# A ternary feed-forward layer: short operations taken off VectorE, quantising two PSUM banks at a time, the last chunk's taps on VectorE

## The chip, the core and the metric

The kernel runs on one core of a Trainium2 chip. The metric is device microseconds of one execution, lower is better. TensorE multiplies matrices into PSUM, VectorE (DVE in the rows), ScalarE (ACT) and GpSimd (POOL) work on elements, SyncE (SP) starts the transfers. The engines run side by side, each through its own list in order, and wait for each other on semaphores. GpSimd doesn't touch PSUM here.

## The reference

Two layers of cross-attention and feed-forward over x of 32 sequences x 256 tokens x 256 features. Layer 0's feed-forward is a mixture of 16 experts, layer 1's is the one that is changed here:

```
def act_quant(x):
    scale = 127.0 / clip(max(abs(x), axis=-1), 1e-05)
    return clip(round(x * scale), -128, 127) / scale
def weight_quant(w):
    scale = 1.0 / clip(mean(abs(w)), 1e-05)
    return clip(round(w * scale), -1, 1) / scale
...
h = bit_linear(layernorm(x), w1)          # 256 -> 1024 features
h = depthwise_conv1d(h, conv_w, conv_b)   # 3 taps along the tokens of a sequence
x = x + tanh(g) * bit_linear(silu(h), w2) # 1024 -> 256 features
```

`bit_linear` is the product of `act_quant` of the activations with `weight_quant` of the weights, so each token needs two scales: one before w1, one before w2.

## The kernel before

x stays in SBUF through the whole kernel (64 tiles of 128 tokens). The stages follow each other: attention 0, routing and experts, attention 1, and from line 1566 on the feed-forward of layer 1. Only this last stage is touched.

A turn handles a pair of sequences, 512 tokens, four tiles; there are 16 turns (`TURNS`). Each engine runs `body(i, par)` for the turns through `pair_turns`, written out for the first two and last six and as a loop between. In one body an engine does pieces of several turns: the order inside the body is written by hand, and with the semaphores it is all that sets the order of the work. The steps of a turn, and who does them:

- `stat` (VectorE, L1626): mean and variance of four tiles; L1637 adds epsilon to the variance. `rsqrt` (GpSimd, L1837): the power -0.5. `centre` (GpSimd, L1843): x minus the mean, a half (one sequence) at a time.
- `token_max` (VectorE, L1641): maximum of the absolute values. `token_scales` (VectorE, L1647 to L1656): five operations on 128x4 values (product with the deviation, clamp and 1/127, back scale, reciprocal, product), all one after the other.
- `quant1` (ScalarE, L1784): scale and round by adding an offset, to fp16. `scaled` (GpSimd, L1851, L1854): offset away, back scale on.
- `turn_x` (TensorE, L1902): transposes a half into bank 0. `high` (ScalarE, L1791) and `low` (VectorE, L1660) split it in two parts for the fp32r product. Bank 0 holds one half at a time, so the second `turn_x` waits for the first `low`.
- `hidden` (TensorE, L1912): eight chunks of 128 hidden features, in banks 1 and 2 by turns. Chunk c needs the tap of chunk c - 2.
- The three taps: `taps` (ScalarE) writes the left tap to a buffer of its own (L1770) and the middle one with the bias to `cv` (L1771). `tap` (VectorE, L1665) adds the right one. `conv` (GpSimd, L1859) adds the left buffer. `silu` (ScalarE, L1777) takes two chunks at once, in place.
- `turn_g` (TensorE, L1922): transposes a half's hidden values into banks 4 to 7, two banks for each of two tiles. `largest` (VectorE, L1671): maximum in each bank. `scales` (VectorE, L1677 to L1682): four operations on 128x2 values. `quant2` (ScalarE, L1760): scale and round, one bank per instruction, four instructions for a half.
- `turn_q2` (TensorE, L1934), `copy_q2` (VectorE, L1686): transposes a quantised tile by bank 3. `second` (TensorE, L1942): product with w2 in bank 3. `residual` (VectorE, L1693): back scale and sum into x. SyncE then stores the half.

A short operation that needs the result of the one before it waits for that on a semaphore, on the same engine too. `wait_alone` (L199) puts a filler operation behind such a wait.

Of the kernel before, what the change touches and what calls it, by code (L numbers as in the profile page):

```python
# [27 lines left out]
P = 128  # L28
# [61 lines left out]
def build(nc, a, out):  # L90

    ctx = ExitStack()
    with ctx:
# [1484 lines left out]
        offset = fb("offset", [P, 1])  # L1578
        dxc = fb("dxc", [P, TPP, D])
        am, asc = (fb(n, [P, TPP]) for n in ("am", "asc"))  # L1580
# [6 lines left out]
        bm, bm1 = fb("bm", [P, TPB, 2]), fb("bm1", [P, TPB])  # L1587
        bsc, binv = ([fb(f"{n}{b}", [P, TPB]) for b in range(PAIR)] for n in ("bsc", "binv"))
# [36 lines left out]
        def _(dve):  # L1625
            def stat(i):  # L1626
                if not early(i, 1):
                    wait(dve, "centred", 2 * i)
                    wait(dve, ("rstd", FFN), i)
                for t in range(TPP):  # L1630
                    xt = x[:, bass.ds(TPP * i + t, 1), :].rearrange("p a b -> p (a b)")
                    dve.bn_stats(dst_[:, t, :], xt).then_inc(S(("bn", FFN)), 1)
                wait_alone(dve, ("bn", FFN), 4 * i + 4)
                for t in range(TPP):
                    dve.bn_aggr(dmv[:, t, :], dst_[:, t, :]).then_inc(S(("mv", FFN)), 1)
                wait(dve, ("mv", FFN), 4 * i + 4)
                dve.tensor_scalar(dvar[:], dmv[:, :, 1], EPS, None, ALU.add).then_inc(S(("var", FFN)), 1)  # L1637

            def token_max(i):
                wait(dve, "centred", 2 * i + 2)  # L1640
                dve.tensor_reduce(am[:], dxc[:], AX.X, ALU.max, apply_absolute_value=True).then_inc(S("am"), 1)  # L1641

            def token_scales(i, par):

                wait(dve, ("rstd", FFN), i + 1)
                wait(dve, "am", 4 * i + 1)
                dve.tensor_tensor(am[:], am[:], drstd[:], ALU.mult).then_inc(S("am"), 1)  # L1647
                wait(dve, "am", 4 * i + 2)
                dve.tensor_scalar(am[:], am[:], 1e-5, 1.0 / 127.0, ALU.max, ALU.mult).then_inc(S("am"), 1)
                wait(dve, "am", 4 * i + 3)  # L1650
                if not early(i, 2):
                    wait(dve, "xq", 2 * (i - 1))
                dve.tensor_scalar(ainv[par][:], am[:], wback[:, 0:1], None, ALU.mult)
                dve.reciprocal(asc[:], am[:]).then_inc(S("am"), 1)
                wait(dve, "am", 4 * i + 4)
                dve.tensor_tensor(asc[:], asc[:], drstd[:], ALU.mult).then_inc(S("asc"), 1)  # L1656
# [6 lines left out]
            def tap(i, par, c):  # L1663
                wait(dve, "mid", 8 * i + c + 1)
                dve.scalar_tensor_tensor(cv[par][:, c, :, 0:SEQ - 1], h_bank(c)[:, :, 1:SEQ], cw[:, c, 2:3],  # L1665
                                         cv[par][:, c, :, 0:SEQ - 1], ALU.mult, ALU.add).then_inc(S("tap"), 1)
# [7 lines left out]
            def scales(i, b):  # L1674
                n = 2 * i + b
                wait(dve, "bm", 4 * n + 4)
                dve.scalar_tensor_tensor(bm1[:], bm[:, :, 0], 1e-5, bm[:, :, 1], ALU.max, ALU.max).then_inc(S("bmax"), 1)  # L1677
                wait(dve, "bmax", 2 * n + 1)
                dve.tensor_scalar(bm1[:], bm1[:], 1.0 / 127.0, None, ALU.mult).then_inc(S("bmax"), 1)
                wait(dve, "bmax", 2 * n + 2)  # L1680
                dve.reciprocal(bsc[b][:], bm1[:]).then_inc(S("bsc"), 1)
                dve.tensor_scalar(binv[b][:], bm1[:], wback[:, 1:2], None, ALU.mult).then_inc(S("binv"), 1)  # L1682
# [15 lines left out]
            dve.memset(offset[:], OFF16)  # L1698
            dve.memset(left[:, :, :, 0:1], 0.0).then_inc(S("ffn_const"), 1)

            def body(i, par):
                if have(i + 1):
                    tap(i + 1, 1 - par, 5)
                if have(i + 4):
                    stat(i + 4)
                if have(i):
                    copy_q2(i, 0, 0)
                if have(i + 2):
                    low(i + 2, 0)
                if have(i + 1):  # L1710
                    tap(i + 1, 1 - par, 6)
                if have(i):
                    copy_q2(i, 0, 1)
# [4 lines left out]
                if have(i):  # L1718
                    largest(i, 1, 0)
                    largest(i, 1, 1)  # L1720
                    scales(i, 1)
                if have(i + 4):
                    token_max(i + 4)
                if have(i + 2):
                    tap(i + 2, par, 0)
                    tap(i + 2, par, 1)
                if have(i):
                    residual(i, 0)
                if have(i + 4):
                    token_scales(i + 4, par)  # L1730
                if have(i + 2):
                    tap(i + 2, par, 2)
                if have(i):
                    copy_q2(i, 1, 0)
                if have(i + 2):
                    tap(i + 2, par, 3)
# [3 lines left out]
                if have(i + 1):  # L1740
                    largest(i + 1, 0, 0)
                if have(i):
# [4 lines left out]
                if have(i + 2):  # L1747
                    tap(i + 2, par, 4)
                if have(i):
                    residual(i, 1)  # L1750
            pair_turns(dve, body, 4)

        @part("scalar")
        def _(act):
            def quant2(i, b, t):
                wait(act, "bsc", 2 * i + b + 1)
                if not early(i, 1):
                    wait(act, "q2T_mm", 4 * (i - 1) + 2 * b + t + 1)
                for h in range(2):
                    ins = act.activation(q2[b][:, t, 512 * h:512 * (h + 1)], g_bank(t, h)[:], ACT.Copy,  # L1760
                                         scale=bsc[b][:, t:t + 1], bias=OFF16)
                ins.then_inc(S("q2"), 1)

            def taps(i, par, c):
                wait(act, "h_mm", 8 * i + c + 1)
                if not early(i, 1):
                    wait(act, "conv", 8 * (i - 1) + c + 1)
                if c == 0 and not early(i, 2):
                    wait(act, "gT_mm", 4 * (i - 1))
                act.activation(left[:, c, :, 1:SEQ], h_bank(c)[:, :, 0:SEQ - 1], ACT.Copy, scale=cw[:, c, 0:1])  # L1770
# [3 lines left out]
            def silu(i, par, s_):  # L1774
                wait(act, "conv", 8 * i + 2 * s_ + 2)
# [19 lines left out]
            def body(i, par):  # L1795
                if have(i + 3):
                    quant1(i + 3, 0)
                if have(i):
                    quant2(i, 0, 0)
                    quant2(i, 0, 1)  # L1800
                if have(i + 1):
                    taps(i + 1, 1 - par, 6)
                if have(i + 2):
                    high(i + 2, 0)
                if have(i + 3):
                    quant1(i + 3, 1)
                if have(i + 1):
                    taps(i + 1, 1 - par, 7)
                if have(i + 2):
                    high(i + 2, 1)  # L1810
                if have(i + 1):
                    silu(i + 1, 1 - par, 1)
                    silu(i + 1, 1 - par, 2)
# [3 lines left out]
                if have(i):  # L1817
                    quant2(i, 1, 0)
                    quant2(i, 1, 1)
                if have(i + 2):  # L1820
                    taps(i + 2, par, 2)
                    taps(i + 2, par, 3)
                if have(i + 1):
                    silu(i + 1, 1 - par, 3)
                if have(i + 2):
                    silu(i + 2, par, 0)
                    taps(i + 2, par, 4)
                    taps(i + 2, par, 5)
# [3 lines left out]
        def _(pool):  # L1832
            def rsqrt(i):
                wait(pool, ("var", FFN), i + 1)
                if not early(i, 1):
                    wait(pool, "asc", i)
# [195 lines left out]
```

## Time and profile before

| | us |
|---|---|
| median of three runs (lowest, highest) | 1853.4 (1849.9, 1858.35) |
| the profiled execution | 1859.39 |
| its span, from the first to the last instruction | 1857.6 |
| feed-forward of layer 1, from the first instruction of its VectorE list to the end | 433.5 (1424.1 to 1857.6) |

The share of busy time on the page is a mean over all stages. For the last one, busy times by stretch of the span are to be read. A stretch from one turn's first `hidden` to the next turn's is one turn: the ten from 1541.3 to 1786.2 hold the loop. In a list of instructions in order of time, a start plus a duration is an end; consecutive instructions of an engine overlap by up to 0.1 us, so what one holds its engine is read from start to start.

### The profile page before, as it was taken

How to read it: one execution, taken by the hardware profiler on the slowest of the kernel's cores; microseconds unless marked ns; L12 is line 12 of the kernel's file. 1: busy time of each engine (PE TensorE's matmuls, PEld its weight loads, DVE VectorE, ACT ScalarE, POOL GpSimd, SP SyncE). 2: the span in 40 equal slices, each digit the busy share in tenths (PEclk: the TensorE clock that was granted, in tenths of full speed). 3: DMA queues.
4: the chain of work that ended last, by engine and by line, in shares of the span. 5: the costliest groups of instructions: out<-in, count | busy, mean ns of one | idle time of the engine just before them, and what ended most of it. 6: DMA issues, size and time to landing. Idle time of an engine off the chain costs nothing.

```text
span 1857.6 us, 45080 instructions
## 1 busy us (share of the span) xinstructions
PE 1602.5 (86%) x15095; PEld 1283.9 (69%) x15096; DVE 1325.1 (71%) x3243; ACT 1014.4 (55%) x1632; POOL 849.0 (46%) x1024
## 2 busy tenths in 40 slices
PE   5999999999749998999967999999994677787787
PEld 4677777777539897888855777777773466666665
DVE  3677777776497664555546787878774699999986
ACT  2565665665413332333323555555553688888895
POOL 2434334334127778000025556555631676766762
PEclk7999999999759999999986999999998699999998
DMA  5222222231004444555541111111100000000001
GB/s 172 59 64 59 69 73 58 62 86 43 1 24 151 162 146 126 157 157 158 158 126 49 43 53 49 40 44 49 52 12 1 0 18 24 23 17 22 23 24 35
DMA packets 123149, 125.02 MB, mean 67 GB/s; under 512 B 12096, under 2 KB 112448, under 8 KB 123072
## 3 DMA queue, kind: packets, MB, share of 16 engines
q1 hardware_dynamic: 110784, 90.42, 16.5%
q0 software_dynamic: 12288, 33.57, 5.6%
q8 instruction: 48, 0.79, 0.2%
q14 instruction: 29, 0.24, 0.0%
HBM read 61.03 MB, written 62.91 MB: 67 GB/s over the span
## 4 chain that ended last, share of the span: by engine, by line
PE 60%; ACT 13%; DVE 12%; POOL 8%; issue 6%; DMA 1%; SPq 0%; ACTq 0%; DVEq 0%; POOLq 0%
PE psum L515 7%; PE psum L1465 7%; PE psum L524 7%; POOL slot_x L1202 7%; PE psum L560 6%; ACT prob L715 5%; PE psum L464 5%; PE psum L537 3%; PE psum L451 3%; PE psum L1480 3%; PE psum L1912 3%; PE psum L482 3%; ACT q L1760 2%; PE psum L1446 2%; DVE cv L1665 2%
## 5 line engine op out<-in xcount | busy, mean ns | idle before, releaser
L715 ACT ACTIVATE prob<-psum 77x2048 f32<-77x2048 f32 x128 | 239.9, 1874 | 129.1 <-PE psum L515 129.1
L864 DVE TENSOR_REDUCE mx<-psum 128x8 f32<-128x616 f32 x256 | 204.4, 798 | 103.8 <-PE psum L482 100.8
L1859 POOL TENSOR_TENSOR cv<-cv,left 128x512 f32<-128x512 f32 x128 | 162.7, 1286 | 87.9 <-DVE cv L1665 87.9
L1202 POOL DMA_INDIRECT slot_x<-xb,slot x128 | 131.5, 1027 | 79.4 <-DVE xb L1250 41.0
L981 POOL TENSOR_TENSOR rstd<-var,half_neg 128x2 f32<-128x2 f32 x64 | 45.8, 715 | 266.3 <-DVE var L810 266.3
L998 POOL TENSOR_TENSOR kBh<-kTh,cst 128x308 fp32r<-128x308 f32 x128 | 87.0, 699 | 145.2 <-ACT kTh L682 64.4
L1465 PE MATMUL psum<-w_gu,xeT 128*128 x576 | 152.4, 387 | 0.0
L1912 PE MATMUL psum<-xqh,w1q 128*128 128x512 f32 x256 | 94.5, 452 | 56.0 <-DVE cv L1665 49.4
L1028 POOL DMA_INDIRECT yg<-slot_y,idx x128 | 126.7, 990 | 34.3 <-issue 34.2
L524 PE MATMUL psum<-prob,vt 77*32 77x256 f32 x2048 | 127.2, 390 | 5.5 <-ACT prob L715 4.1
L1540 DVE TENSOR_TENSOR he<-ge,psum 128x128 f32<-128x128 f32 x144 | 41.5, 288 | 122.4 <-ACT ge L1531 122.4
L1465 PEld LDWEIGHTS psum<-w_gu,xeT 128*128 128x128 f32 x576 | 107.3, 191 | 23.5 <-issue 10.3
L482 PE MATMUL psum<-kBh,qh 64*128 64x308 f32 x512 | 107.6, 417 | 16.2 <-DVE mx L864 10.9
L1531 ACT ACTIVATE ge<-psum 128x128 f32<-128x128 f32 x144 | 39.9, 277 | 142.7 <-PE psum L1465 142.7
L1770 ACT ACTIVATE left<-psum,cw 128x510 f32<-128x510 f32 x128 | 89.2, 697 | 49.4 <-PE psum L1912 44.0
L722 ACT ACTIVATE oR<-psum 128x512 f32<-128x512 f32 x128 | 76.4, 597 | 67.7 <-PE psum L524 67.7
L482 PEld LDWEIGHTS psum<-kBh,qh 64*128 64x128 f32 x512 | 49.2, 189 | 83.6 <-issue 58.1
L1665 DVE SCALAR_TENSOR_TENSOR cv<-psum,cw,cv 128x510 f32<-128x510 f32 x128 | 93.9, 742 | 15.8 <-ACT cv L1771 14.6
L1771 ACT ACTIVATE cv<-psum,cb,cw 128x512 f32<-128x512 f32 x128 | 101.0, 789 | 0.0
L977 POOL MEMSET mx<- 128x256 f32 x2 | 0.6, 313 | 219.1 <-DMA slot_y<-ye 219.1
L524 PEld LDWEIGHTS psum<-prob,vt 77*32 77x32 f32 x2048 | 60.9, 111 | 53.0 <-ACT prob L715 15.7
L1912 PEld LDWEIGHTS psum<-xqh,w1q 128*128 128x128 f32 x256 | 43.2, 200 | 76.3 <-DVE cv L1665 62.8
(236 smaller groups left out, 4813.7 us busy)
## 6 DMA issues: line engine op xcount, KB each, us to landing
slot_x<-zeros SPq DMA_DIRECT2D x32, 576.0 KB, 4.5
xe<-slot_x SPq DMA_DIRECT2D x144, 128.0 KB, 2.0
slot_y<-ye SPq DMA_DIRECT2D x144, 128.0 KB, 1.7
x<-in_x SPq DMA_DIRECT2D x32, 256.0 KB, 3.0
out<-x SPq DMA_DIRECT2D x32, 256.0 KB, 2.1
ctx<-in_ctxT SPq DMA_DIRECT2D x32, 154.0 KB
slot_x<-xb,slot POOLq DMA_INDIRECT x128, 2.4
w_dn<-in_We_down SPq DMA_DIRECT2D x2, 1024.0 KB, 6.0
```

What stands on the lines that cost most here:

```text
L482: mm = pe.matmul(pair[:, 512 * g:512 * g + 4 * CTX], qh[par][rows, hf, t * P:(t + 1) * P], kBh[par][rows, hf].rearrange("p s k -> p (s k)" ...
L515: mm = pe.matmul(banks[j][0:CTX, r * SEQ:(r + 1) * SEQ], w_, m_, start=n == 0, stop=n == 3)
L524: mm = pe.matmul(banks[r // 2][32 * c:32 * (c + 1), r % 2 * SEQ:(r % 2 + 1) * SEQ], vt[0:CTX, par, 4 * r + c, :], prob[0:CTX, 4 * r + c, : ...
L560: mm = pe.matmul(pj[:, t * D:(t + 1) * D], o_[:, k, t * P:(t + 1) * P], w_[:, 1, k, :], start=n == 0 and k == 0, stop=n == 2 and k == 1)
L715: act.activation(prob[0:CTX, HH * hf:HH * (hf + 1), :].rearrange("p h n -> p (h n)"), row_banks[0:CTX, :], ACT.Exp, scale=DK ** -0.5).then ...
L864: dve.tensor_reduce(mx[:, t, :].rearrange("p (g s r) -> p g s r", g=2, s=2)[:, :, :, 2 * hf:2 * hf + 2], pair.rearrange("p (g c) -> p g c" ...
L1028: pool.indirect_dma_start(yg[par][:, n, :], None, slot_y[:], bass.IndirectOffsetOnAxis(ap=idx[par][:, n:n + 1], axis=0)).then_inc(S(f"yg{p ...
L1202: pool.indirect_dma_start(slot_x[:], bass.IndirectOffsetOnAxis(ap=slot[:, k, TPB * i + t:TPB * i + t + 1], axis=0), xb[r][:, t, :], None). ...
L1465: mm = pe.matmul(bk(r % 2, 1)[:, 0:2 * INTER], xeT[r % 2][:, k, :], weights_of(w_gu[:, k], register), start=k == 0, stop=k == 1)
L1665: dve.scalar_tensor_tensor(cv[par][:, c, :, 0:SEQ - 1], h_bank(c)[:, :, 1:SEQ], cw[:, c, 2:3], cv[par][:, c, :, 0:SEQ - 1], ALU.mult, ALU. ...
L1859: pool.tensor_tensor(o, o, left[:, c, :, :].rearrange("p b n -> p (b n)"), ALU.add).then_inc(S("conv"), 1)
L1912: mm = pe.matmul(banks[1 + c % 2][:], w1q[:, k, c * P:(c + 1) * P], part_[:, k, :, :].rearrange("p b n -> p (b n)"), start=n == 0 and k == ...
```

## The change

- `token_scales` goes. The variance's epsilon, the product with the deviation, the clamp, the back scale and the product after the reciprocal become GpSimd operations on 128x4 values (`rsqrt`, `token_least`, `token_scale`); VectorE keeps the maximum (`token_max`) and the reciprocal (`over_scale`).
- `scales` becomes one maximum over three values (two banks and a column that holds 1e-5) and one reciprocal. The factor 127 goes to ScalarE (a 128x2 activation at the head of `quant2`, which then waits for it), the back scale to GpSimd (`scale_back`).
- `quant2` reads two banks in one instruction.
- For chunk 7 (`SIDES` = 7) ScalarE writes no left tap and GpSimd adds none: VectorE adds the right and then the left tap from PSUM.
- Each of the four lists is put in another order.

The core of the diff:

```diff
             def stat(i):
...
-                wait(dve, ("mv", FFN), 4 * i + 4)
-                dve.tensor_scalar(dvar[:], dmv[:, :, 1], EPS, None, ALU.add).then_inc(S(("var", FFN)), 1)
...
-            def token_scales(i, par):
...
+            def over_scale(i):
+                wait(dve, "least", 2 * i + 2)
+                dve.reciprocal(rcp[:], low_am[:]).then_inc(S("rcp"), 1)
...
             def tap(i, par, c):
                 wait(dve, "mid", 8 * i + c + 1)
...
+                if c < SIDES:
+                    after.then_inc(S("tap"), 1)
+                else:
+                    after.then_inc(S("side"), 1)
+                    wait(dve, "side", (HC - SIDES) * i + c - SIDES + 1)
+                    dve.scalar_tensor_tensor(cv[par][:, c, :, 1:SEQ], h_bank(c)[:, :, 0:SEQ - 1], cw[:, c, 0:1],
+                                             cv[par][:, c, :, 1:SEQ], ALU.mult, ALU.add).then_inc(S("tap"), 1)
...
             def scales(i, b):
...
+                dve.tensor_reduce(bm1[b][:], bm[:], AX.X, ALU.max).then_inc(S("bmax"), 1)
+                wait(dve, "bmax", n + 1)
+                dve.reciprocal(rmax[b][:], bm1[b][:]).then_inc(S("rmax"), 1)
...
             def quant2(i, b, t):
-                wait(act, "bsc", 2 * i + b + 1)
+                if t == 0:
+                    wait(act, "rmax", 2 * i + b + 1)
+                    act.activation(bsc[b][:], rmax[b][:], ACT.Copy, scale=127.0).then_inc(S("bsc"), 1)
+                    wait(act, "bsc", 2 * i + b + 1)
...
-                for h in range(2):
-                    ins = act.activation(q2[b][:, t, 512 * h:512 * (h + 1)], g_bank(t, h)[:], ACT.Copy,
-                                         scale=bsc[b][:, t:t + 1], bias=OFF16)
-                ins.then_inc(S("q2"), 1)
+                act.activation(q2[b][:, t, :], psum[:, (4 + 2 * t) * 512:(6 + 2 * t) * 512], ACT.Copy,
+                               scale=bsc[b][:, t:t + 1], bias=OFF16).then_inc(S("q2"), 1)
...
             def rsqrt(i):
+                wait(pool, ("mv", FFN), 4 * i + 4)
+                pool.tensor_tensor(dvar[:], dmv[:, :, 1], repeat(eps[:], [[0, TPP]]), ALU.add).then_inc(S(("var", FFN)), 1)
...
+            def token_least(i, par):
+                wait(pool, ("rstd", FFN), i + 1)
+                wait(pool, "am", i + 1)
+                pool.tensor_tensor(low_am[:], am[:], drstd[:], ALU.mult).then_inc(S("least"), 1)
+                wait_alone(pool, "least", 2 * i + 1)
+                pool.tensor_scalar(low_am[:], low_am[:], 1e-5, 1.0 / 127.0, ALU.max, ALU.mult).then_inc(S("least"), 1)
+                wait(pool, "least", 2 * i + 2)
+                pool.tensor_tensor(ainv[par][:], low_am[:], repeat(wback[:, 0:1], [[0, TPP]]), ALU.mult).then_inc(S("ainv"), 1)
+            def token_scale(i):
+                wait(pool, "rcp", i + 1)
...
+                pool.tensor_tensor(asc[:], rcp[:], drstd[:], ALU.mult).then_inc(S("asc"), 1)
...
+            def scale_back(i, b):
+                wait(pool, "bmax", 2 * i + b + 1)
...
+                pool.tensor_tensor(binv[b][:], bm1[b][:], repeat(wback127[:], [[0, TPB]]), ALU.mult).then_inc(S("binv"), 1)
```

The new order of one body; a number ahead of a name is the turn beside i, two numbers in brackets are half and tile (or bank), one is the chunk:

- VectorE: largest(1,0), +1 tap(5), largest(1,1), +1 tap(6), +2 low(0), scales(1), +1 tap(7), +2 low(1), +3 over_scale, residual(0), +4 stat, copy_q2(1,0), +1 largest(0,0), +2 tap(0), copy_q2(1,1), +1 largest(0,1), +1 scales(0), +2 tap(1), +2 tap(2), residual(1), +4 token_max, +1 copy_q2(0,0), +2 tap(3), +2 tap(4), +1 copy_q2(0,1)
- ScalarE: quant2(1,0), quant2(1,1), +1 silu(3), +3 quant1(0), +2 taps(0), +2 taps(1), +3 quant1(1), +2 taps(2), +1 quant2(0,0), +1 quant2(0,1), +2 taps(3), +2 taps(4), +2 silu(0), +2 taps(5), +2 taps(6), +2 silu(1), +3 high(0), +2 taps(7), +2 silu(2), +3 high(1)
- GpSimd: +1 conv(1 to 5), +3 rsqrt, +1 conv(6), +3 token_least, +3 token_scale, +3 scaled(0), scale_back(1), +4 centre(0), +2 conv(0), +4 centre(1), +3 scaled(1), +1 scale_back(0)
- TensorE: turn_g(1,0), turn_q2(0,1), +1 hidden(5), +1 hidden(6), turn_g(1,1), +2 turn_x(0), +1 hidden(7), second(0), +2 turn_x(1), +2 hidden(0), turn_q2(1,0), +1 turn_g(0,0), +2 hidden(1), turn_q2(1,1), +1 turn_g(0,1), +2 hidden(2), second(1), +2 hidden(3), +2 hidden(4), +1 turn_q2(0,0)

## Rows read from the trace of the kernel before

**Rows 1.** The page's shares: busy us, share of the span, instructions of each engine.
```profile
PE 1602.5 (86%) x15095; PEld 1283.9 (69%) x15096; DVE 1325.1 (71%) x3243; ACT 1014.4 (55%) x1632; POOL 849.0 (46%) x1024
```

**Rows 2.** Busy us (instructions) by stretch; then PE clock, DMA share, GB/s.
```profile
1424.10:1446.50 22.40, 3.25 (x17) 2.14 (x17) 13.54 (x49) 4.49 (x10) 13.11 (x13) 0.57 0.00 0
1446.50:1541.30 94.80, 71.87 (x409) 53.98 (x409) 78.58 (x164) 78.42 (x124) 65.83 (x58) 0.87 0.04 12
1541.30:1786.20 244.90, 193.53 (x1400) 151.75 (x1400) 234.94 (x491) 213.44 (x341) 171.03 (x150) 0.99 0.07 22
1639.70:1663.90 24.20, 19.05 (x140) 14.90 (x140) 23.63 (x51) 21.32 (x35) 17.14 (x16) 1.00 0.06 22
1786.20:1807.20 21.00, 18.76 (x141) 14.96 (x141) 17.31 (x35) 20.01 (x32) 14.28 (x13) 1.00 0.08 26
1807.20:1857.60 50.40, 37.77 (x284) 30.56 (x284) 32.28 (x70) 27.55 (x42) 10.88 (x9) 0.90 0.10 32
```

**Rows 3.** VectorE in order of time: start, us, line, operation, count.
```profile
1641.99 0.62 DVE L1677 SCALAR_TENSOR_TENSOR bm<-bm 128x2 f32<-128x2 f32 x1
...
1643.05 1.22 DVE L1641 TENSOR_REDUCE am<-dxc 128x4 f32<-128x1024 f32 x1
...
1646.27 1.28 DVE L1647 TENSOR_TENSOR am<-am,drstd 128x4 f32<-128x4 f32 x1
1647.59 0.97 DVE L1649 TENSOR_SCALAR am<-am 128x4 f32<-128x4 f32 x1
...
1649.60 0.16 DVE L1654 RECIPROCAL asc<-am 128x4 f32<-128x4 f32 x1
...
1649.89 0.75 DVE L1665 SCALAR_TENSOR_TENSOR cv<-psum,cw,cv 128x510 f32<-128x510 f32 x1
...
1654.92 0.47 DVE L1677 SCALAR_TENSOR_TENSOR bm<-bm 128x2 f32<-128x2 f32 x1
...
1655.82 0.74 DVE L1665 SCALAR_TENSOR_TENSOR cv<-psum,cw,cv 128x510 f32<-128x510 f32 x1
```

**Rows 4.** GpSimd in order of time, in the same turn.
```profile
1645.00 2.54 POOL L1859 TENSOR_TENSOR cv<-cv,left 128x512 f32<-128x512 f32 x2 [2.40 <-DVE cv L1665]
1647.49 1.04 POOL L1851 TENSOR_TENSOR xq<-q,offset 128x512 f32<-128x512 f16 x1
```

**Rows 5.** GpSimd's groups by line: count, busy us, mean ns, idle before.
```profile
L1837 POOL TENSOR_TENSOR drstd<-dvar,half_neg 128x4 f32<-128x4 f32 x16 | 16.2, 1015 | 72.6 <-DVE dvar L1637 72.6
...
L204 POOL TENSOR_TENSOR carrier<-half_neg 128x1 f32<-128x1 f32 x32 | 6.3, 198 | 2.6
```

**Rows 6.** ScalarE in order of time, in the same turn.
```profile
1646.29 0.69 ACT L1770 ACTIVATE left<-psum,cw 128x510 f32<-128x510 f32 x1 [0.29 <-PE psum L1912]
1646.87 0.77 ACT L1771 ACTIVATE cv<-psum,cb,cw 128x512 f32<-128x512 f32 x1
...
1648.76 2.01 ACT L1777 ACTIVATE cv<-cv 128x1024 f32<-128x1024 f32 x2
...
1655.44 0.90 ACT L1784 ACTIVATE q<-dxc,asc 128x256 f16<-128x256 f32 x2
1656.24 2.41 ACT L1760 ACTIVATE q<-psum,bsc 128x512 f16<-128x512 f32 x4
```

**Rows 7.** ScalarE's groups by line and form: a small activation.
```profile
L739 ACT ACTIVATE logits<-psum 128x32 f32 x24 | 4.7, 197 | 1.4
```

**Rows 8.** TensorE in order of time: a second product, what follows.
```profile
1654.00 1.05 PE L1942 MATMUL psum<-w2q,q2T 128*128 128x256 f16 x8
...
1655.98 0.60 PE L1902 MATMUL psum<-cst,xq 128*128 128x128 f32 x4
1656.62 0.73 PE L1912 MATMUL psum<-xqh,w1q 128*128 128x512 f32 x2
...
1657.65 0.62 PE L1934 MATMUL psum<-ident,q 128*128 128x128 f16 x8
```

**Rows 9.** GpSimd in order of time, at the stage's start.
```profile
1427.45 2.03 POOL L1843 TENSOR_TENSOR dxc<-x,dmv 128x512 f32<-128x512 f32 x2
```

More of the change, by code:

```diff
@@ L1717, in body @@
                     low(i + 2, 1)
[L1718 to L1726, printed above, removed]
+                if have(i + 3):
+                    over_scale(i + 3)
                 if have(i):
@@ L1741, in body @@
                     largest(i + 1, 0, 0)
+                if have(i + 2):
+                    tap(i + 2, par, 0)
                 if have(i):
@@ L1747, in body @@
                 if have(i + 2):
-                    tap(i + 2, par, 4)
+                    tap(i + 2, par, 1)
+                    tap(i + 2, par, 2)
                 if have(i):
                     residual(i, 1)
+                if have(i + 4):
+                    token_max(i + 4)
+                if have(i + 1):
+                    copy_q2(i + 1, 0, 0)
+                if have(i + 2):
+                    tap(i + 2, par, 3)
+                    tap(i + 2, par, 4)
+                if have(i + 1):
+                    copy_q2(i + 1, 0, 1)
             pair_turns(dve, body, 4)
@@ L1774, in silu @@
             def silu(i, par, s_):
-                wait(act, "conv", 8 * i + 2 * s_ + 2)
+                wait(act, "conv", SIDES * i + min(2 * s_ + 2, SIDES))
+                if 2 * s_ + 2 > SIDES:
+                    wait(act, "tap", 8 * i + 2 * s_ + 2)
                 o = cv[par][:, 2 * s_:2 * s_ + 2, :, :].rearrange("p c b n -> p (c b n)")
@@ L1795, in body @@
             def body(i, par):
+                if have(i):
+                    quant2(i, 1, 0)
+                    quant2(i, 1, 1)
+                if have(i + 1):
+                    silu(i + 1, 1 - par, 3)
                 if have(i + 3):
                     quant1(i + 3, 0)
[L1798 to L1813, printed above, removed]
                 if have(i + 2):
@@ L1847, in scaled @@
                 wait(pool, "q1", 2 * i + b + 1)
+                wait(pool, "ainv", i + 1)
                 if not early(i, 1):
@@ L1957, in body @@
                 if have(i + 2):
-                    hidden(i + 2, 2)
-                    hidden(i + 2, 3)
+                    turn_x(i + 2, 1)
+                    hidden(i + 2, 0)
                 if have(i):
@@ L1964, in body @@
                 if have(i + 2):
-                    hidden(i + 2, 4)
+                    hidden(i + 2, 1)
                 if have(i):
```

155 lines of the change are left out of this document (77 added, 78 removed).

## The prediction

> **What bounds the kernel now.** I read the page's busy shares first: TensorE 86%, VectorE 71% of the span [rows 1]. Such a share is a mean over stages, so next came the busy times by stretch. The change lies in the last stage alone, 1424.1 to 1857.6. There the ten turns from 1541.3 to 1786.2 take 24.49 us each, and VectorE is busy 234.94 of those 244.90 us; in the single turn at 1639.7 it is busy 23.63 of 24.20, ScalarE 21.32, TensorE 19.05, GpSimd 17.14 [rows 2]. VectorE sets the turn. The row to put beside it is 1786.2 to 1807.2: the kernel has no statistics, maxima or scales of a later turn left to do there, VectorE falls to 17.31, and the turn takes 21.0 with ScalarE busy 20.01 [rows 2]. So the next engine stands some 3 us below VectorE.
>
> Then the order of time inside one turn. VectorE's 128x4 product takes 1.28 us and ends at 1647.55; GpSimd's two additions end at 1647.54. The 128x4 scaling ends at 1648.56, GpSimd's subtraction at 1648.53 [rows 3, 4]. A reciprocal of the same size, with GpSimd idle, takes 0.16 [rows 3]. So most of what the short operations cost is not work: they stand until GpSimd's instruction has ended. The reader is to see that the five token operations hold VectorE from 1646.27 to 1649.89, 3.62 us, and the four bank operations 1.06 (1641.99 to 1643.05) and 0.90 (1654.92 to 1655.82) [rows 3].
>
> **VectorE, per turn.** Token scales: 3.62 becomes one reciprocal, which holds the engine about 0.1 when independent work follows: -3.5. Bank scales: 1.96 becomes twice a six-element maximum, a dependent reciprocal and the handover, 0.4 a pair: -1.15. The variance's addition goes, about -0.15. The last chunk's left tap comes in: one more instruction of 0.75 [rows 3], and since it needs the first one's result it can't overlap it: +0.8. Sum -4.0: 24.2 becomes 20.2. The price of the small maximum and of a reciprocal beside a running GpSimd instruction isn't in the trace. Below: 0.16, the reciprocal's row. Above: the length of a GpSimd instruction, 1.27 [rows 4], should they stand like the product. I take 0.16, the row of the same operation; the upper end is a rival below.
>
> The Trainium skill, "SBUF — State Buffer", section "Who interferes with whom", says that a VectorE instruction with two SBUF inputs contends with a GpSimd instruction that reads SBUF, and that the maximum never contends on trn2. The rows of the product agree; no run here shows the maximum's.
>
> **ScalarE, per turn.** One left tap goes: the next starts 0.58 after it [rows 6], -0.58. Quantising: four 512-wide instructions hold the engine about 2.28 of their 2.41; two 1024-wide ones cost between the Silu's 1.0 each (2.01 for two) and nothing saved [rows 6]. I take 1.04, nearest to the Silu: -0.4 over both halves. Added: two 128x2 scalings, 0.20 each like the small activation [rows 7], with a wait on themselves that I put at 0.05: +0.5 (at worst 0.2 more each). Net -0.5: ScalarE's own work becomes some 20.6 to 20.8, now above VectorE's 20.2.
>
> **GpSimd, per turn.** One addition of 1.27 goes [rows 4]. Eight short operations come in: variance plus epsilon, the product, a filler, the clamp, the back scale, the token scale, two bank back scales. Bounds: 0.20, the 128x1 operation, and 1.02, the power on 128x4 [rows 5]. I take 0.20, the row that is plain arithmetic as well, and 0.5 for the waits between them: +2.1. Net +0.85: 18.0. TensorE's work stays 19.05.
>
> **The turn that comes out.** With four engines at 18 to 21 the order of the lists decides. I walk a turn from A, the start of ScalarE's taps of chunk 0 (1.24 for a chunk, its middle ready at A+1.36) [rows 6], with 0.75 for a VectorE tap [rows 3]; on TensorE 1.03 for a chunk's product, 1.98 for a second product, 0.64 for a transposition of x [rows 8]. Each handover is put at 0.05.
> - Chunk 2 needs bank 1 back: VectorE's tap 0 ends at A+2.15, its product is ready for ScalarE at A+3.5. ScalarE has done chunk 1 and a half of the token quantising (0.80) [rows 6] at A+3.3. Idle 0.2.
> - Bank maximum of the other half: tap 0, a copy, a reduction, the scales: ready at A+4.35; ScalarE asks at A+4.75. Hidden.
> - Chunks 3 and 4, the first Silu at A+9.5: GpSimd must have added chunk 1. It does the scaling of one half, a centring, chunk 0, a centring, the other scaling, and reaches A+9.45. Even.
> - Chunks 5 and 6, a Silu, the high part of the next x to A+14.5, chunk 7's middle, a Silu to A+16.1. The second high part needs TensorE, which does chunk 7's product at A+12.9, the second product to A+15.9 and the transposition to A+16.5. Idle 0.4. This is where the new wait is: TensorE behind VectorE's tap of chunk 5.
> - ScalarE's quantising wants the maximum of A+15.7: hidden. Behind its self-wait stand the last Silu and the token quantising. The last Silu at A+19.3 needs GpSimd's chunk 6 at A+17.05: hidden. GpSimd's token scale waits for VectorE's reciprocal, which waits for GpSimd's clamp (A+17.75) and is behind the second low part (A+17.85): even. Behind that reciprocal stand the residual, the statistics and a copy for which TensorE waits. The token quantising starts at A+20.3, the next A at 21.1.
>
> So ScalarE's chain is the turn, with 0.6 to 0.7 of idle; each pause also shows the last 0.1 of an instruction that otherwise overlaps. I take 21.4. The mean of the ten turns lies 0.29 above the single turn [rows 2]; I leave that as it is: 21.7 against 24.49, 2.8 for each of ten turns, **-28**.
>
> **The ends of the stage.** The first four turns take 94.80 [rows 2]. The first has no second layer yet and stays near 21; the others follow the new turn: 20.8 + 3 x 21.7 = 85.9, **-9**. The run-in of 22.40 [rows 2] to the first product: the token scales of turn 1, with all that they wait for, no longer stand before turn 0's high parts. Statistics to 2.0, centring (2.03 for two) [rows 9] to 4.1, the maximum to 5.4, power and clamp to 6.3, quantising from 6.9, scaling of the first half to 10 and, after the next turn's centring, of the second to 14.1, low parts to 16: **-6**. The turn at 1786.2 already is ScalarE's: **-0.4**. The tail of 50.40 [rows 2]: one half's transposition has moved ahead of the last chunk, so its quantising comes some 2.4 earlier; the three halves that remain each save little: **-3**. No transfer changes its place or size; SyncE's stores still wait on the residual.
>
> Sum -46 us. The profiled execution took 1859.4 (span 1857.6 and 1.8 around it), so 1813 by it; the median of the runs shown is 1853.4, 6 lower, and the forecast is **1807**.
>
> **The rivals.**
> - *The ring of waits is longer than the walk* (20%). For it: several steps are even within 0.1 us, and pauses in one list delay the others. Against: each list has only 20 to 21 of work. At 22.4 to 23.4 a turn, fourteen turns give back 14 to 28: 1820 to 1835.
> - *The short operations left on VectorE still stand* (8%): three reciprocals and two maxima a turn, up to 1.27 each but mostly half of that; VectorE at 22 to 24, time 1822 to 1848, at the far end no change.
> - *GpSimd becomes the bound* (6%), the one on the slower side. Its place is the token chain between chunks 6 and 0, its price that of a short operation. At the power's 1.02, eight of them make 8.2 in place of 1.6: GpSimd has 17.1 - 1.3 + 8.2 + 0.5 = 24.5 and some 0.6 of waits for the reciprocal and the taps, 25.1 a turn; fourteen turns at +0.6 are +9: about 1862. It decides from 0.95 an operation. Against it: the 128x1 row at 0.20.
> - *Moving work between the two engines gains nothing* (5%): what leaves VectorE comes back as waits of GpSimd for it, and the turn stays at 24.2: within 5 us of 1853. Against it: the operations that the rows show standing are the ones that leave VectorE's list [rows 3].
>
> The Trainium skill, "Perfetto Trace Analysis", section "Optimizing Scalar/DVE Operations", warns of that last case: as GpSimd and VectorE share a read port, offloading between those two might not help.
>
> **How the numbers follow.** Forecast 61%, at 20.6 to 22.2 in place of 21.4, times fourteen turns: 1796 to 1819. A measurement of this kernel tells some 0.5%, 9 us, from no change. Faster takes the forecast, the ring and most of the standing operations, 0.87; same the no-gain case and the latter's far end, 0.06; slower GpSimd's, 0.07. The range reaches into the ring's upper part and a little below the forecast's low end, for a run-in and tail that gain more: 1791 to 1832.
>
> **What would show it.** Right: a turn of 21 to 22 with ScalarE busy over 95%; VectorE some 20 with no short operation over 0.2; GpSimd's at about 0.2; the first product some 16 after the stage's start. Wrong: VectorE's reciprocals at up to 1.3, or GpSimd's short operations near 1, or idle of ScalarE before its high part or chunk 2 well over 1 us a turn.

## The result, and the profile after

The changed kernel takes 1800.18 us (median of five runs, 1797.98 to 1801.08) against 1853.4: a ratio of 0.9708, 95% interval 0.9692 to 0.9724, so 53 us faster. Its profiled execution took 1801.08 with a span of 1799.3. The forecast was 1807, its range 1791 to 1832.

The page's shares of the kernel after; they answer to [rows 1]:

```profile
PE 1593.5 (89%) x15095; PEld 1274.6 (71%) x15096; DVE 1268.7 (71%) x3118; ACT 1002.1 (56%) x1584; POOL 850.2 (47%) x1136
```

VectorE's share is what it was, 71%, because the span shrank with its work. The stretches say more. They are cut where those of [rows 2] were: run-in, four turns, ten turns, a single turn, the turn after, tail; busy us of PE, PEld, DVE, ACT, POOL, then granted clock, DMA share, GB/s:

```profile
1421.50:1438.30 16.80, 4.12 (x16) 2.47 (x16) 7.61 (x32) 2.90 (x6) 12.34 (x21) 0.50 0.00 0
1438.30:1522.10 83.80, 69.25 (x426) 51.62 (x426) 68.04 (x145) 77.29 (x117) 68.75 (x85) 0.94 0.04 13
1522.10:1733.30 211.20, 191.84 (x1400) 149.44 (x1400) 198.97 (x421) 205.28 (x311) 172.79 (x220) 1.00 0.08 25
1628.00:1649.20 21.20, 19.14 (x141) 14.96 (x141) 19.98 (x43) 20.51 (x32) 17.30 (x22) 1.00 0.07 25
1733.30:1754.30 21.00, 19.21 (x141) 14.97 (x141) 17.22 (x33) 20.59 (x32) 13.61 (x15) 1.00 0.08 26
1754.30:1799.30 45.00, 33.86 (x266) 26.33 (x266) 28.55 (x55) 24.97 (x34) 9.66 (x11) 0.90 0.11 36
```

Ten turns lost 33.7 us (24.49 to 21.12 each), the four ahead of them 11.0, the run-in 5.6, the tail 5.4, the turn after nothing; the stage also began 2.6 earlier, which the change doesn't touch. Together 58.3, the difference of the spans. In the ten turns ScalarE is now busy 205.28 of 211.20, 97%.

VectorE of the kernel after, in order of time (start, us, line, operation, count); they answer to [rows 3]:

```profile
1635.08 0.16 DVE L1675 TENSOR_REDUCE bm<-bm 128x2 f32<-128x6 f32 x1
1635.27 0.17 DVE L1677 RECIPROCAL rmax<-bm 128x2 f32<-128x2 f32 x1
...
1648.97 0.17 DVE L1647 RECIPROCAL rcp<-low_am 128x4 f32<-128x4 f32 x1
```

GpSimd in the same turn (in brackets the idle time before, and what ended it); they answer to [rows 4] and [rows 5]:

```profile
1634.57 1.27 POOL L1883 TENSOR_TENSOR cv<-cv,left 128x512 f32<-128x512 f32 x1
...
1647.85 0.21 POOL L1844 TENSOR_TENSOR low_am<-am,drstd 128x4 f32<-128x4 f32 x1
...
1648.30 0.23 POOL L1846 TENSOR_SCALAR low_am<-low_am 128x4 f32<-128x4 f32 x1
...
1649.21 0.20 POOL L1854 TENSOR_TENSOR asc<-rcp,drstd 128x4 f32<-128x4 f32 x1 [0.40 <-DVE rcp L1647]
```

ScalarE in the same turn; they answer to [rows 6] and [rows 7]:

```profile
1635.87 0.20 ACT L1757 ACTIVATE bsc<-rmax 128x2 f32<-128x2 f32 x1
1636.17 2.12 ACT L1761 ACTIVATE q<-psum,bsc 128x1024 f16<-128x1024 f32 x2
...
1647.73 0.60 ACT L1794 ACTIVATE xqh<-psum 128x512 fp32r<-128x512 f32 x1 [0.21 <-PE psum L1930]
```

The short maximum and the reciprocal behind it take 0.16 and 0.17 while a GpSimd addition runs (1634.57 to 1635.84), the token scale's reciprocal 0.17; GpSimd's short operations take 0.20 to 0.23; quantising a half takes 2.12 where it took 2.41; ScalarE waits 0.21 for TensorE before the second high part.

### The profile page after: what moved, and what is told of

It is laid out like the page before. It is cut to its first block, busy times and chain, and to the rows that moved or that the text cites. A ratio compares the mean times of both kernels' runs of the same rounds, so it can differ in the third digit from the quotient of the medians.

```text
span 1799.3 us, 45051 instructions
## 1 busy us (share of the span) xinstructions
PE 1593.5 (89%) x15095; PEld 1274.6 (71%) x15096; DVE 1268.7 (71%) x3118; ACT 1002.1 (56%) x1584; POOL 850.2 (47%) x1136
## 4 chain that ended last, share of the span: by engine, by line
PE 65%; ACT 12%; POOL 8%; DVE 7%; issue 6%; DMA 1%; SPq 0%; ACTq 0%; DVEq 0%; POOLq 0%
PE psum L515 8%; PE psum L1465 7%; PE psum L524 7%; POOL slot_x L1202 7%; PE psum L560 6%; ACT prob L715 5%; PE psum L464 5%; PE psum L1940 5%; PE psum L451 4%; PE psum L1480 3%; PE psum L537 3%; PE psum L482 3%; PE psum L1970 2%; ACT cv L1772 2%; PE psum L1446 2%
## 5 line engine op out<-in xcount | busy, mean ns | idle before, releaser
L1883 POOL TENSOR_TENSOR cv<-cv,left 128x512 f32<-128x512 f32 x112 | 141.5, 1286 | 16.2 <-DVE cv L1656 16.1
L515 PE MATMUL psum<-qh,kBh 32*77 32x256 f32 x1024 | 82.2, 309 | 14.5 <-ACT prob L715 14.4
L1480 PE MATMUL psum<-w_dn,heT 128*128 x288 | 86.0, 381 | 0.0
```

What stands on the lines that cost most here:

```text
L515: mm = pe.matmul(banks[j][0:CTX, r * SEQ:(r + 1) * SEQ], w_, m_, start=n == 0, stop=n == 3)
L1480: pe.matmul(bk(r % 2, 2)[:, 0:D], heT[r % 2][:], weights_of(w_dn[:], register), start=True, stop=True).then_inc(S("ye_mm"), 1)
L1883: pool.tensor_tensor(o, o, left[:, c, :, :].rearrange("p b n -> p (b n)"), ALU.add).then_inc(S("conv"), 1)
```

## The experiments

Theory A is the prediction's: VectorE's list set the turn, mostly by short operations that stood behind GpSimd; with these gone ScalarE's list sets it, and the new order makes little of its own. Theory B: the order of the lists is what sets the turn, or there is some other new bound. Each kernel ran beside the kernel before, and its ratio is to those runs. The mean turn is that of ten turns of the profiled execution, from ScalarE's second high part of the fifth turn to that of the fifteenth.

| kernel | median us | ratio, 95% interval | mean turn us |
|---|---|---|---|
| before | 1852 to 1855 | | 24.50 |
| after | 1800.2 | 0.9692 to 0.9724 | 21.13 |
| new order, operations of before | 1864.4 | 1.0026 to 1.0075 | 25.62 |
| old order, operations of after | 1855.4 | 0.9985 to 1.0030 | 24.23 |
| old order, token scales alone | 1852.0 | 0.9970 to 1.0017 | 24.15 |
| after, token scales back | 1814.4 | 0.9747 to 0.9835 | 22.42 |
| after, bank scales back | 1842.4 | 0.9918 to 0.9958 | 24.26 |
| after, one bank per quantising | 1807.4 | 0.9723 to 0.9770 | 21.73 |
| after, chunk 7's left tap back | 1814.4 | 0.9762 to 0.9800 | 22.18 |
| after, chunk 6's left tap moved too | 1812.3 | 0.9719 to 0.9813 | 22.00 |
| after, factor 127 on GpSimd | 1798.2 | 0.9668 to 0.9719 | 20.92 |
| after, three products added | 1840.1 | 0.9903 to 0.9944 | 23.91 |
| after, three reciprocals added there | 1810.4 | 0.9731 to 0.9816 | 21.76 |
| after, the reciprocals in a gap | 1798.4 | 0.9684 to 0.9721 | 21.11 |

For the kernels in the new order, fourteen times the difference of their turns gives the difference of their times to within 4 us: what happens, happens in the turns. Diffs are against the kernel after, those of the two kernels in the old order against the kernel before, and those of the two kernels with added reciprocals against the run shown just ahead of each.

**Order against operations.** First, the new lists with all the operations as before (the whole of the diff of the operations undone):

```diff
             def scales(i, b):
...
+                dve.scalar_tensor_tensor(bm1[:], bm[:, :, 0], 1e-5, bm[:, :, 1], ALU.max, ALU.max).then_inc(S("bmax"), 1)
...
-                    over_scale(i + 3)
+                    token_scales(i + 3, 1 - par)
```

> All four edits of operations undone, the new order of the four lists kept. Theory A (the short operations cost VectorE 3.6 and 1.96 us a turn wherever they stand): VectorE back at about 24 a turn, 1835 to 1850. Theory B (they cost what GpSimd's running instruction makes them wait, and the new order puts the five token operations where GpSimd has nothing to run): the token operations take 5 x 0.2 = 1.0, the bank operations 0.9 to 1.0 a half as they still meet an addition, the left tap 0.75 less: VectorE 20.0 + 0.15 + 0.9 + 1.2 - 0.75 = 21.5, ScalarE 20.6 + 0.6 + 0.4 - 0.6 = 21.0, a turn of 21.6 to 22: 1806 to 1813.

It took 1864, slower than before and outside both ranges. In nine of its ten turns TensorE's clock fell for a while (0.87 to 0.94 in the mean of a turn). The tenth, with the columns of the stretches:

```profile
1761.79:1786.65 24.86, 19.36 (x140) 15.01 (x140) 24.03 (x51) 21.53 (x36) 17.27 (x15) 1.00 0.07 22
```

At full clock too it takes 24.86, more than the 24.0 to 24.3 of the kernel before, so the order alone gains nothing there either; this rests on that one turn. Then one part of the operations in the old order:

```diff
-                if have(i + 4):
-                    token_scales(i + 4, par)
...
                     scales(i + 1, 0)
+                if have(i + 4):
+                    over_scale(i + 4)
```

> The kernel before with one part of the change: the token operations go to GpSimd (with the reciprocal left on VectorE), in the old order, at the places nearest to the old ones. If VectorE's length was the bound and the operations on its list were it: VectorE 24.2 - 3.6 = 20.6, ScalarE 21.3, a turn of 21.5 to 22.5, 1812 to 1828. If the order of the lists is what brought it: 1840 or more.

1852, and yet VectorE was busy only 21.31 of a turn of 23.98 (1618.09 to 1642.07), ScalarE 21.23. Its waits (engine, line, for what: us in total, times, longest; 1541 to 1786):

```profile
ACT q L1774 <- POOL asc L1843: 22.9, 10, 2.3
```

The work left VectorE and came back as 2.3 us a turn of ScalarE waiting for the token scale. In that kernel the bank scales stood ahead of the reciprocal, so it could still be these that made it late. The third run takes that out: all four edits of the operations, in the old order.

```diff
-                dve.scalar_tensor_tensor(bm1[:], bm[:, :, 0], 1e-5, bm[:, :, 1], ALU.max, ALU.max).then_inc(S("bmax"), 1)
...
+                dve.tensor_reduce(bm1[b][:], bm[:], AX.X, ALU.max).then_inc(S("bmax"), 1)
...
                     scales(i + 1, 0)
+                if have(i + 4):
+                    over_scale(i + 4)
...
                     conv(i, par, 4)
+                if have(i - 1):
+                    scale_back(i - 1, 0)
```

> Kernel before with all four edits of the operations (token scales, bank scales, two-bank quantising, the last chunk's left tap) in the order of before. If what held the kernel with the token scales alone at 1852 was the bank scales standing in front of its reciprocal, the operations carry the gain: 1803 to 1822, turns of 21.3 to 22.5. If the old order makes the waits (its token quantising is first in ScalarE's list and waits for a token scale that is now made late): 1832 to 1855, turns of 23 to 24.3 with every engine under 21.

1855, like before. One of its turns, with the columns of the stretches:

```profile
1636.87:1661.10 24.23, 18.89 (x142) 14.90 (x141) 19.98 (x43) 20.59 (x32) 17.46 (x23) 1.00 0.06 22
```

ScalarE's waits over 1541 to 1786:

```profile
ACT left L1770 <- PE psum L1945: 18.4, 11, 2.2
ACT q L1786 <- POOL asc L1855: 15.2, 10, 1.9
```

Busy times like those of the kernel after, 19.98 on VectorE and 20.59 on ScalarE, and a turn 3.1 us longer, without a low clock (1.00). ScalarE waits some 1.5 us a turn for the token scale, which GpSimd makes behind the scaling of the other half, and 1.8 for the next turn's first chunk, whose high part stands behind that quantising in ScalarE's list. So neither the operations alone (0) nor the order alone (+9) gain anything: the 53 us belong to the two together. Theory A as told ("the operations leave VectorE, so the turn shrinks") falls, and so does B in its plain form. That is shown for these two orders; whether a smaller repair of the old one would do was not tried.

**The parts, undone one at a time in the new order.** The token scales back on VectorE, at the place of `over_scale`:

```diff
-                    over_scale(i + 3)
+                    token_scales(i + 3, 1 - par)
```

> Only the token scales are put back on VectorE (five operations, where its one reciprocal stands now, and the variance's addition). Theory A: VectorE 20.0 + 3.6 = 23.6, 1830 to 1837. Theory B: at this place GpSimd waits, so 0.17 to 0.25 an operation, VectorE 21.0 beside ScalarE's 20.6: 1800 to 1806.

1814, between both. VectorE's operations in two turns:

```profile
1637.12 0.15 DVE L1650 TENSOR_TENSOR am<-am,drstd 128x4 f32<-128x4 f32 x1
...
1640.70 0.98 DVE L1639 TENSOR_SCALAR dvar<-dmv 128x4 f32<-128x4 f32 x1
...
1663.40 0.17 DVE L1639 TENSOR_SCALAR dvar<-dmv 128x4 f32<-128x4 f32 x1
```

GpSimd in the first of the two:

```profile
1640.62 1.04 POOL L1864 TENSOR_TENSOR xq<-q,offset 128x512 f32<-128x512 f16 x1 [4.85 <-ACT q L1799]
```

At this place GpSimd has nothing to do: it waits 4.85 us. The product that took 1.28 [rows 3] takes 0.15. The variance's addition stands (0.98) in one turn, where GpSimd has just begun, and not (0.17) in the next. At full clock the turns alternate in the same way, 22.72 and 21.89: ScalarE waits 1.67 and 0.83 before chunk 2's left tap, where the kernel after waits 0.11, since that chunk's product waits for chunk 0's tap, which stands behind these operations in VectorE's list. The price of a short operation is thus set by what GpSimd does at that moment.

The bank scales back:

```diff
-                dve.tensor_reduce(bm1[b][:], bm[:], AX.X, ALU.max).then_inc(S("bmax"), 1)
...
+                dve.scalar_tensor_tensor(bm1[:], bm[:, :, 0], 1e-5, bm[:, :, 1], ALU.max, ALU.max).then_inc(S("bmax"), 1)
...
+                dve.tensor_scalar(bm1[:], bm1[:], 1.0 / 127.0, None, ALU.mult).then_inc(S("bmax"), 1)
```

> Only the bank scales are put back on VectorE (four operations a half, none on ScalarE and GpSimd). VectorE 20.0 + 1.2 = 21.2, ScalarE 20.5 - 0.6 = 19.9. If ScalarE's list sets the turn and VectorE is just below: a turn of 21.2 to 21.6, 1800 to 1806. If the three-value maximum was what brought the gain: 1815 or more.

1842, far above the first range: the dearest part, +42. Its turns take 23.9 to 24.2, but for one of 26.8 in which the clock fell (0.87). VectorE of that kernel:

```profile
1638.63 0.60 DVE L1675 SCALAR_TENSOR_TENSOR bm<-bm 128x2 f32<-128x2 f32 x1
1639.26 0.97 DVE L1677 TENSOR_SCALAR bm<-bm 128x2 f32<-128x2 f32 x1
1640.27 0.17 DVE L1679 RECIPROCAL bsc<-bm 128x2 f32<-128x2 f32 x1
1640.35 1.00 DVE L1680 TENSOR_SCALAR binv<-bm,wback 128x2 f32<-128x2 f32 x1
```

GpSimd at the same time:

```profile
1638.16 1.05 POOL L1859 TENSOR_TENSOR dxc<-x,dmv 128x512 f32<-128x512 f32 x1
1639.16 1.05 POOL L1868 TENSOR_TENSOR xq<-q,offset 128x512 f32<-128x512 f16 x1
1640.29 1.04 POOL L1871 TENSOR_TENSOR xq<-xq,ainv 128x512 f32<-128x512 f32 x1
```

ScalarE behind it:

```profile
1640.55 2.12 ACT L1760 ACTIVATE q<-psum,bsc 128x1024 f16<-128x1024 f32 x2 [1.02 <-DVE bsc L1679]
```

Three of the four end 0.02 us after a GpSimd instruction; together they hold VectorE 2.64 where the kernel after needs 0.29 (1635.08 to 1635.37), and ScalarE waits 1.02 for them. In the same turn it waits another 2.3 (0.63, 0.52, 0.71 and 0.48) before the left taps of chunks 1, 2, 3 and 5, whose products come late because VectorE's low part and taps stand behind the bank scales. In the order of before the same four held it 1.06 and 0.90 [rows 3], and in the new order with all operations of before, 2.59 (1643.26 to 1645.85) and 1.51 (1657.94 to 1659.45): the new order made them dearer, which is at least part of why it was slower alone: undoing them by themselves already brings the turn to 24.0 of its 24.86 at full clock.

One bank per quantising instruction:

```diff
-                act.activation(q2[b][:, t, :], psum[:, (4 + 2 * t) * 512:(6 + 2 * t) * 512], ACT.Copy,
...
+                for h in range(2):
+                    ins = act.activation(q2[b][:, t, 512 * h:512 * (h + 1)], g_bank(t, h)[:], ACT.Copy,
...
```

> Only the quantising goes back to one bank an instruction. ScalarE 4 x 0.57 in place of 2 x 1.0 a half: +0.5 a turn. If ScalarE sets the turn, all of it shows: fourteen turns, 1804 to 1809. If it has slack (VectorE or the ring of waits sets the turn): 1798 to 1802.

1807.4, inside the first range: the turn grows by 0.60, twice 0.30 (2.42 against 2.12 for a half), so ScalarE's longer list shows in full.

Chunk 7's left tap back on ScalarE and GpSimd:

```diff
-        SIDES = HC - 1
+        SIDES = HC
...
+                    conv(i + 1, 1 - par, 7)
```

> Only chunk 7's left tap goes back to ScalarE and its addition to GpSimd. ScalarE +0.58, GpSimd +1.27, VectorE -0.78. If ScalarE sets the turn: +0.6, 1805 to 1811, or more where GpSimd's later chunk holds the last Silu. If VectorE does: a turn 0.3 shorter or the same, 1794 to 1800.

1814, 3 us beyond either. Its turns are of two kinds:

```profile
1595.56:1618.35 22.79, 20.48 (x140) 16.37 (x140) 19.62 (x41) 21.04 (x33) 18.63 (x23) 0.93 0.07 23
1618.35:1640.25 21.90, 19.32 (x140) 14.92 (x140) 19.38 (x41) 21.02 (x33) 18.56 (x23) 1.00 0.07 24
```

At full clock a turn is 21.90, +0.7 for 0.58 of ScalarE's work; in four of the ten the granted clock fell for a while to the lower level (0.93 in the mean) and the turn took some 0.8 more.

The other way, chunk 6's left tap on VectorE too:

```diff
-        SIDES = HC - 1
+        SIDES = HC - 2
...
-                    conv(i + 1, 1 - par, 6)
```

> Kernel after, with chunk 6's left tap on VectorE too, so that ScalarE and GpSimd have one tap less. If ScalarE's list alone sets the turn, its 0.58 less shows: 20.6 a turn, 1790 to 1795. If the wait for VectorE's taps is next (chunk 6's second tap stands before the low part and chunk 7, for which TensorE and ScalarE wait), the gain is given back: 1798 to 1812, turns of 21.0 to 22.0 with ScalarE idle by 0.5 to 1.5 us of them.

```profile
1546.61:1568.12 21.51, 19.18 (x140) 14.85 (x140) 20.52 (x44) 19.92 (x30) 16.09 (x21) 1.00 0.08 26
1568.12:1590.71 22.59, 20.62 (x140) 16.20 (x140) 20.64 (x44) 20.02 (x31) 16.10 (x21) 0.92 0.07 23
```

1812: ScalarE's list is 0.6 shorter and the turn is longer, 21.51 at full clock and 22.59 where it fell. At full clock ScalarE waits 0.72 before the first high part and 0.54 before the second, where the kernel after waits at most 0.17 and 0.21. ScalarE alone does not set the turn.

The factor 127 on GpSimd, so that ScalarE loses its two 128x2 activations:

```diff
-                    act.activation(bsc[b][:], rmax[b][:], ACT.Copy, scale=127.0).then_inc(S("bsc"), 1)
...
+                pool.tensor_tensor(bsc[b][:], rmax[b][:], repeat(c127[:], [[0, TPB]]), ALU.mult).then_inc(S("bsc"), 1)
```

> The factor 127 on the bank scales moves from ScalarE to GpSimd, which has pauses of 0.4 and 3 us a turn: behind chunk 6's addition for one half, behind chunk 0's for the other. ScalarE loses two activations of 0.20 with their waits, 0.6 a turn. If ScalarE sets the turn: 20.6 to 20.8, 1792 to 1796. If VectorE or the ring of waits is right behind: 1797 to 1801. If the hand-over by GpSimd is late: over 1801.

The turn shrinks by 0.2, not 0.6, and the time (1798.2) can't be told from that of the kernel after, since the intervals overlap. But ScalarE's own list shrank by no more than that. From the second high part to the quantising behind it takes some 0.61 where it took 0.79; at the other half it waits up to 0.23 for GpSimd's factor, and the 0.96 stays 0.94. So the 0.6 was too much, and the run does not tell whether the ring of waits is right behind ScalarE.

**What VectorE's time costs, and where.** Three dependent 128x4 operations without use were added to VectorE's list, as products and as reciprocals at one place, then as reciprocals at another:

```diff
+            def more(i):
+                for k in range(3):
+                    wait(dve, "extra", 3 * i + k)
+                    dve.tensor_tensor(extra[:], extra[:], extra[:], ALU.mult).then_inc(S("extra"), 1)
...
                     copy_q2(i + 1, 0, 1)
+                    more(i + 1)
```

> Adds to each turn three products of 128x4 SBUF values with themselves, each waiting for the one before, on VectorE at the end of its body, where GpSimd runs five additions in a row; nothing reads them. If such an operation stands until GpSimd's instruction has ended: 1.0 to 1.27 each, 3.5 a turn, of which 1.2 is VectorE's slack: a turn of 23 to 23.5, 1824 to 1833. If they take their own 0.2: 0.6 a turn, inside the slack, 1798 to 1803.

```diff
-                    dve.tensor_tensor(extra[:], extra[:], extra[:], ALU.mult).then_inc(S("extra"), 1)
+                    dve.reciprocal(extra[:], extra[:]).then_inc(S("extra"), 1)
```

> Kernel after, with three dependent 128x4 reciprocals (values of no use) at the place where the run with three added products had those. If only some operations stand behind GpSimd's additions and a reciprocal does not, VectorE is held 0.5 us a turn, 0.7 with the waits, of which it has 1.2 spare: 1799 to 1807. If every short operation stands there, as the three products did (2.5 us a turn): 1831 to 1845.

```diff
                     tap(i + 2, par, 3)
+                if have(i + 1):
+                    more(i + 1)
...
                     tap(i + 2, par, 4)
...
-                    more(i + 1)
```

> Kernel after with the same three added reciprocals, but between the taps of chunks 3 and 4, where VectorE idled 0.50 us in the run that had them at the end of its list. If the place decides what VectorE's time costs, the idle takes them: turns of 21.1 to 21.3, 1797 to 1804. If every 0.6 us of VectorE's time costs 0.5 of the turn wherever it stands: turns of 21.6 to 21.8, 1805 to 1812, as in that run.

VectorE of the kernel with three products:

```profile
1659.17 2.21 DVE L1653 TENSOR_TENSOR extra<-extra 128x4 f32<-128x4 f32 x3
```

VectorE of the kernel with three reciprocals there:

```profile
1638.58 0.75 DVE L1662 SCALAR_TENSOR_TENSOR cv<-psum,cw,cv 128x510 f32<-128x510 f32 x1 [0.50 <-ACT cv L1780]
...
1639.84 0.59 DVE L1653 RECIPROCAL extra<-extra 128x4 f32<-128x4 f32 x3
1640.76 0.69 DVE L1675 TENSOR_REDUCE bm<-psum 128x1 f32<-128x512 f32 x1 [0.32 <-issue]
```

VectorE of the kernel with the reciprocals in the gap:

```profile
1634.71 0.75 DVE L1662 SCALAR_TENSOR_TENSOR cv<-psum,cw,cv 128x510 f32<-128x510 f32 x1
1635.37 0.59 DVE L1653 RECIPROCAL extra<-extra 128x4 f32<-128x4 f32 x3
1635.96 0.75 DVE L1662 SCALAR_TENSOR_TENSOR cv<-psum,cw,cv 128x510 f32<-128x510 f32 x1
```

GpSimd of the kernel with three products:

```profile
1656.15 5.01 POOL L1891 TENSOR_TENSOR cv<-cv,left 128x512 f32<-128x512 f32 x4
```

GpSimd of the kernel with three reciprocals there:

```profile
1636.83 5.01 POOL L1891 TENSOR_TENSOR cv<-cv,left 128x512 f32<-128x512 f32 x4
```

Beside the same four additions, three products take 2.21 and three reciprocals 0.59: the first stand, the second don't. That was the expected part. The products' time, 1840, lies above the expected 1833: at full clock the turn is 23.4, as forecast, but in three of the ten the clock fell (0.93) and they took 24.75 to 25.27. At full clock 2.21 us thus cost 2.2, and none of VectorE's idle paid for it. Not expected was the reciprocals' time, 1810 in place of at most 1807: 0.9 us (0.59, and 0.32 of idle behind them) made the turn 0.6 longer although VectorE idles over 1 us of it. The last run says why. In the 0.50 gap ahead of chunk 4's tap the same reciprocals cost nothing (1798.4, a turn of 21.11). Behind that gap VectorE of the kernel after works without a pause from 1640.82 to the reciprocal at 1648.97: taps of chunks 4 to 7, maxima, low parts. TensorE and ScalarE wait on that stretch. TensorE of the kernel with three reciprocals there, at its product for chunk 7:

```profile
1642.76 0.72 PE L1948 MATMUL psum<-xqh,w1q 128*128 128x512 f32 x2 [0.86 <-DVE cv L1662]
```

ScalarE of that kernel, at its first high part:

```profile
1643.98 0.60 ACT L1802 ACTIVATE xqh<-psum 128x512 fp32r<-128x512 f32 x1 [1.06 <-PE psum L1948]
```

Chunk 7's product waits for chunk 5's tap, and the first high part, which overwrites what that product reads, waits for the product: 0.59 to 1.08 a turn, where the kernel after waits at most 0.17. Before the second high part both kernels wait the same, 0.2. So the turn is a ring: ScalarE's list, with a stretch of about 8 us that runs through VectorE and TensorE. Work was paid in ScalarE's list and at the places tried in that stretch; in the gap ahead of it, it was free. That also fits chunk 6's tap: 0.75 more in the stretch, 0.58 less on ScalarE, and 0.3 more a turn at full clock.

## Why the prediction was right, and where it was off

- *What bounds the kernel, and what comes next.* Forecast for a turn: VectorE 20.2, ScalarE 20.6 to 20.8, GpSimd 18.0 with 0.5 of waits in it, TensorE 19.05. Measured: 19.98, 20.51, 17.30, 19.14. VectorE's 20.2 is in part luck: it takes savings of 4.0 from the turn's length, 24.2, not from the 23.63 that VectorE was busy; its busy time fell by 3.65.
- *Prices taken from far rows.* The small maximum and the reciprocal at 0.16: 0.16 and 0.17. GpSimd's short operations at 0.20: 0.20 to 0.23, so the upper bound of 1.02, and with it the slower side, did not occur. The two-bank quantising at 0.2 saved a half: 0.30. The 128x2 activation 0.20 as taken. The Trainium skill, "SBUF — State Buffer", section "Who interferes with whom", says that a tensor_reduce, which the small maximum is, never contends on trn2; the row at 1635.08, beside the running addition, agrees.
- *The new wait.* The walk had ScalarE idle 0.4 before the second high part; it is 0.21 there. ScalarE's idle in all, forecast at 0.6 to 0.7, is 0.6 a turn (211.20 less 205.28, over ten). The 21.4 came out as 21.1 to 21.2.
- *The mis-sized term: ten turns at -28, measured -33.7.* Some 2.8 is the turn itself (21.4 against 21.12), 2.9 the allowance of 0.29 a turn that was carried over from the kernel before. That allowance was not a cost of every turn. Two of its ten turns took 25.8 and the others 24.2 or so, and in these two TensorE's clock fell (kernel before; columns as in [rows 2]):

```profile
1550.00:1553.50 3.50, 1.26 (x8) 0.85 (x8) 3.33 (x8) 2.38 (x3) 2.36 (x3) 1.00 0.00 0
1553.50:1557.00 3.50, 3.50 (x20) 3.04 (x17) 2.99 (x5) 1.35 (x2) 3.37 (x4) 0.53 0.01 2
```

TensorE had been busy only 1.26 of 3.50 us; then the granted clock was 0.53, nearly all at the lower level of 1.2 GHz, and VectorE had to wait for TensorE's results (0.51 and 1.04 us). In the kernel after the clock is 1.00 in all ten turns. In the four turns before them the mean clock rose from 0.87 to 0.94, which may be part of their -11.0 against a forecast of -9; no run parts the two.
- *The ends.* The run-in -6 was -5.6; the turn at 1786 -0.4 was 0; the tail -3 was -5.4, a term that was guessed from small savings and not walked.
- *The sum.* -46 against -55.7 by the same stretches; the medians differ by 53.2, since the profiled execution of before lay 6 above its median. The ring rival (22.4 to 23.4 a turn) did not occur, and the short operations left on VectorE do not stand.
- *Right sum, wrong weights.* The steps priced VectorE's time by the engine: token scales -3.5, bank scales -1.15, left tap +0.8. Undone in the new order they cost 1.3, 3.1 and, for the tap, 1.05 a turn (3.1 and 1.05 are 2.8 and 0.7 in the turns at full clock). The bank scales weigh most: ScalarE's quantising waits for them, and so do the taps behind them. The token scales weigh little because the new order put them where GpSimd is idle. That VectorE's length set the turn, the first step of the prediction, does not hold by itself: in the old order VectorE's busy time fell to 19.98 and the turn stayed at 24.23. The prediction's walk followed the new order step by step and came within 0.3 of the turn, but the account credited the saving to the operations. The rival that moving gains nothing (5%) is what happens in the old order: 1852 and 1855.
- The Trainium skill, "Perfetto Trace Analysis", section "Optimizing Scalar/DVE Operations", warns that offloading between GpSimd and VectorE might not help. Here it depends on the order: 0.9708 with the new one, 0.9985 to 1.0030 with the old.

What stays open: how much of the new order's gain lies in which list. Only the lists as a whole were exchanged.

## What to carry to other kernels

When several engines are each nearly as busy as the turn is long, taking work off the busiest one can give nothing, as here, until the lists are put in an order that no longer waits; change both and walk the turn, rather than adding savings by engine. An engine's idle time is worth only what its place is worth: put added work into the gap before a wait, and test a place with a harmless operation. Before carrying an average over from the old profile, look at whether it is a cost of every turn or of a few, and of what.

## What the runs showed of the hardware

- A short VectorE operation's price depends on its kind and on what GpSimd runs at that moment: a 128x4 product 0.15 with GpSimd idle and 1.28 beside an addition [rows 3]; a scaling of 128x2 0.97 and 1.00 beside one (bank scales back); a reciprocal 0.16 to 0.18 and a small maximum 0.16 beside one (three dependent reciprocals 0.59).
- Single turns in which the clock fell took longer than the turns at 1.00 of the same kernel: by 1.6 us in the kernel before, 0.7 to 0.9 with chunk 7's tap back, 1.1 with chunk 6's moved, 2.8 with the bank scales back. Not every one did: with the token scales back it was 22.63 at 0.92 beside 22.72 at 1.00. In the kernel before, a wait of TensorE of 2.24 us up to 1552.28 was followed by a fall and one of the same length up to 1577.96 was not, so one long wait alone does not tell which turn it is.
